# The own group's comparison in an expert choice: a table of raised probabilities, built by GpSimd in the loop, in place of a test for equality

## The chip, the cores and the metric

The kernel runs on the 8 cores of one Trainium2 chip, with no exchange between them. The metric is the device time of the slowest core in microseconds (us), as the median of several runs. The engines are TensorE (PE, matmuls), VectorE (DVE), ScalarE (ACT), GpSimd (POOL) and SyncE (SP, which issues the DMAs). Each works through its own instructions in the order in which they are written; they wait for each other through semaphores.

## What is computed

The input x holds 32 sequences of 32 tokens with 128 features. Four layers follow on each other; the change is in the first one, in the choice of tokens by experts:

```python
# L0: attention over 16 heads, then
tok = x.reshape(-1, d)                          # 1024 tokens
gate = jax.nn.softmax(tok @ Wgate.T, axis=-1)   # 8 experts
k_cap = bs // E                                 # 128 tokens for each expert
vals, idx = jax.lax.top_k(gate.T, k_cap)
g = _ln(tok[idx_flat], mlp_g, mlp_b)            # and only these pass the expert
y = (gelu(g @ fc1s[e].T + b1s[e]) @ fc2s[e].T + b2s[e]) * w
tok = tok.at[idx_flat].add(y)
```

L1 and L2 are layers with a shift, a scale and a gate from the condition vector and small two-matmul networks; L3 is attention within each sequence over its first 20 tokens, in two directions.

A token of an expert is among the 128 highest exactly when fewer than 128 of the 1024 tokens stand ahead of it. One stands ahead if its probability is higher, or if it is equal and its index is lower. The kernel counts these instead of sorting.

## The kernel before

Each core owns 4 sequences (128 tokens, group 0 in its own order) and writes only their output. For the count it needs the gate probabilities of all 1024 tokens, so every core computes the attention and the gate logits of all 8 groups of 128 tokens. This is the loop over `i` from 0 to 8 (`G` = 8) on each engine, software-pipelined: round `i` makes queries and keys of group `i`, transposes them and computes the scores of group `i-1`, and the softmax and gate logits of group `i-2`. One round takes about 11 us. Behind the loop comes the expert stage, in which TensorE runs the first and second matmuls of the 8 experts for the core's own tokens (`expert_first`, line 1223, `expert_second`, line 1239), ScalarE their activation (line 509), VectorE bias and weighted sum. Then come four small networks and the graph attention, one short dependent step after another.

The order of instructions on every engine is written by hand. What bears on the change:

- `gate_logits(n)` (lines 737 and 740) and `gate_probs(n)` (lines 748 to 761) on VectorE make the probabilities `prob` for a batch of groups: batch 0 is groups 0 to 2 and is ready in round 5, batch 1 groups 3 to 5 in round 8, groups 6 and 7 follow singly. `padj` is `prob`, raised by the tiny factor 1 + TIE for those groups whose tokens stand ahead of the core's own ones.
- In round 5 TensorE spreads the own probabilities along the free axis and ScalarE copies them to `own_p` (in the memory of `wout_nat`): [128, 8 experts, 128 own tokens].
- `compare(g)` on VectorE (line 765) writes the marks `cmp[:, g]`: own probability lower than that of the partition's token of group `g`. It is run for groups 0 to 7; 0 at the end of round 6, 1 early in round 7, 2 in round 8, the others behind the loop.
- `same` (VectorE, line 868, at the end of round 8) marks own tokens of equal probability, and GpSimd multiplies it by the triangle `tri` (line 423), which keeps the pairs in which the partition's token has the lower index. Both lie in the memory of `wv`, which is free after round 2.
- TensorE counts: `count(marks)` (line 1212) runs 8 matmuls with a column of ones. Between the experts it counts six groups of `cmp`, then `same_before`, and later the last two groups. From the count VectorE makes the weights of the experts (`wgt`, line 911), which the sum over the experts waits for.
- Other work that the steps speak of: on VectorE the maximum of the scores (line 714), the scores less the maximum (line 721), the sum over the exponential (line 725), the sum of squares `ss` over `sq` (line 684), the scaling of queries and keys (line 692) and the sum into x (line 859), behind which TensorE transposes the last group (line 1039). On ScalarE the exponential of the scores (line 493), that of the gate (line 503) and the logarithm for the root (line 465). On GpSimd the division of the softmax (line 357), once a round, and three instructions for `aoff` (lines 410 to 414), which is read behind the experts.
- TensorE's `folded_values(7)` (line 1062) waits for `gsub` of group 6, which VectorE makes (line 740) behind comparison 3.

Of the kernel before, what the change touches and what calls it, by code (L numbers as in the profile page):

```python
# [21 lines left out]
BF16 = mybir.dt.bfloat16  # L22
I32 = mybir.dt.int32
U8 = mybir.dt.uint8
ALU = mybir.AluOpType
# [3 lines left out]
P = 128  # L29
# [56 lines left out]
def build(nc, T):  # L86
    with ExitStack() as ctx:
# [47 lines left out]
        def row(name):  # L135
# [45 lines left out]
        cmp = sb("cmp", [P, G, E, P], BF16)  # L181
        same, same_before = (wv[:, j * E * P // 2:(j + 1) * E * P // 2].bitcast(BF16).rearrange("p (e t) -> p e t", e=E)
                             for j in range(2))
        wgt = sb("wgt", [P, E])
# [96 lines left out]
            "gate_step gsub_done gexp_done prob_done padj_done")  # L281
        own_mm, own_copied, cmp_done, same_done, before_done, count_mm, wgt_done = sems(
            "own_mm own_copied cmp_done same_done before_done count_mm wgt_done")
        stat2, vpe2_done, rstd2_done, xnm_done, g_mm, gT_done = sems("stat2 vpe2_done rstd2_done xnm_done g_mm gT_done")
# [52 lines left out]
        def _(pool):  # L337
# [32 lines left out]
            for i in range(2, G + 1):  # L370
# [36 lines left out]
                if i == 6:  # L407

                    pool.wait_ge(amask_done, 1)
                    PS(aoff[:, :], amask[:, :], -NEG, NEG, ALU.mult, ALU.add).then_inc(aneg_done, 1)  # L410
                    pool.wait_ge(vb_done, 1)
                    PS(vb[:, :], vb[:, :], row("b_bias"), 0.0, ALU.add, ALU.add).then_inc(aneg_done, 1)
                    pool.wait_ge(aneg_done, 2)
                    PT(aoff[:, :], aoff[:, :], vb[:, :], ALU.add).then_inc(aoff_done, 1)
# [6 lines left out]

            pool.wait_ge(same_done, 1)
            PT(same_before[:, :, :], same[:, :, :], tri.unsqueeze(1).to_broadcast([P, E, P]), ALU.mult).then_inc(before_done, 1)

# [221 lines left out]
        def _(dve):  # L646
# [116 lines left out]
            def compare(g):  # L763

                V.tensor_tensor(cmp[:, g, :, :], own_p[:, :, :], over(padj[:, g, :], E, P), ALU.is_lt).then_inc(cmp_done, 1)  # L765

# [19 lines left out]
            for i in range(G + 1):  # L786
# [15 lines left out]
                if 2 <= i + 1 < G:  # L802
                    normalize(i + 1)
                if i == G - 1:
                    compare(1)
                if i == G:
# [33 lines left out]
                if 2 <= i < 2 + GB:  # L840
# [3 lines left out]
                    for b in (i - 2,):  # L844
                        bs = slice(N * b, N * (b + 1))
                        V.transpose(attnT_own[bs, :, bs], by_head(attn_own[bs, :])).then_inc(own_T, 1)
                if i == 6:
                    dve.wait_ge(own_copied, 2)
                    compare(0)
# [14 lines left out]
                if i == G:  # L864
                    copy_u4(G - 2)
                    compare(2)
                    gate_probs(1)
                    V.tensor_tensor(same[:, :, :], own_p[:, :, :], over(prob[:, 0, :], E, P), ALU.is_equal).then_inc(same_done, 1)

# [135 lines left out]
        def _(pe):  # L1005
# [314 lines left out]
            for e in range(3, E):  # L1320
                if e == 3:

                    pe.wait_ge(gsub_done, 4)
                    pe.wait_ge(cmp_done, COUNTED)
                    for g in range(COUNTED):
                        count(cmp[:, g, :, :], first=(g == 0))
                    pe.wait_ge(before_done, 1)
                    count(same_before)
                if e == HELD:
                    for g in range(COUNTED, G - 1):  # L1330
                        pe.wait_ge(cmp_done, g + 1)
                        count(cmp[:, g, :, :])
                    pe.wait_ge(cmp_done, G)
                    count(cmp[:, G - 1, :, :], last_one=True).then_inc(count_mm, 1)
                expert_second(e)
                if e + 3 < E:
                    expert_first(e + 3)
# [167 lines left out]
```

## Time and profile before

| | |
|---|---|
| median of 3 runs | 155.53 us (154.76 to 155.66) |
| the profiled execution | 155.57 us |
| span of its slowest core (5) | 153.8 us |
| spans of the 8 cores | 150.2 to 153.8 us |
| mean granted clock, cores 0, 3, 4 | 0.989, 0.989, 0.978 |
| mean granted clock, the others | 0.998 to 1.000 |
| PE busy | 136.8 us (89%) |
| DVE busy | 117.4 us (76%) |
| ACT busy | 110.7 us (72%) |
| POOL busy | 32.8 us (21%) |

The span goes from the first to the last instruction of a core; the time of an execution holds a little more around it. The granted clock is TensorE's, as a share of full speed. In the rows below, times are us from the start of the span, the second number is the duration, and "[1.65 <-DVE gsub L740]" says that the engine stood idle for 1.65 us before the row and what ended that. Neighbouring instructions of an engine overlap a little, so the distance from start to start is less than the duration. The names are those of the memory written and read (`out<-in`). All rows are of core 5, where nothing else is said.

### The profile page before, as it was taken

What the parts mean: (1) busy time and instruction counts of PE and PEld (TensorE: products, weight loads), DVE (VectorE), ACT (ScalarE), POOL (GpSimd) and SP (SyncE); (2) the same over time, 40 slices, a digit from 0 to 9 for tenths busy, and PEclk for the clock granted to TensorE, in tenths of its full rate; (3) what the DMA queues carried; (4) which work ended last, traced back from release to release, by engine and by line L of the source; (5) the groups of instructions that cost most, each with busy time, mean ns of one, the idle gap of its engine ahead of it and who ended that gap; (6) DMA issues with size and microseconds to landing.
All of it is one profiled execution on the core that took longest, in us unless ns stands there. A gap on an engine that the chain in (4) does not pass through costs nothing.

```text
span 153.8 us, 4907 instructions; the slowest of 8 cores (150.2 to 153.8 us)
## 1 busy us (share of the span) xinstructions
PE 136.8 (89%) x1956; PEld 98.4 (64%) x1956; DVE 117.4 (76%) x265; ACT 110.7 (72%) x248; POOL 32.8 (21%) x59
## 2 busy tenths in 40 slices
PE   7699699999999999887899978886999999989982
PEld 5376285875655657446468556775999776666741
DVE  0364998996998998999999998899986823434493
ACT  3101599798799889599799795798899487776270
POOL 1202890302017042049250021115000101110000
PEclk9999999999999999999999999999999999999999
DMA  5699989900170610802700000000000000000000
GB/s 98 156 364 382 321 253 314 227 25 4 15 261 5 228 45 4 258 19 27 257 0 4 4 0 4 0 4 0 4 4 2 2 4 0 0 0 0 4 0 21
DMA packets 3919, 12.77 MB, mean 83 GB/s; under 512 B 692, under 2 KB 1208, under 8 KB 3640
## 3 DMA queue, kind: packets, MB, share of 16 engines
q1 hardware_dynamic: 3896, 12.45, 27.0%
q8 instruction: 16, 0.26, 0.7%
q14 instruction: 7, 0.06, 0.1%
HBM read 12.38 MB, written 0.07 MB: 81 GB/s over the span
## 4 chain that ended last, share of the span: by engine, by line
PE 45%; DVE 23%; issue 14%; ACT 12%; DMA 3%; POOL 1%; SPq 0%; ACTq 0%; DVEq 0%; POOLq 0%
PE PS_ALL L1026 7%; PE PS_ALL L1019 6%; PE PS_ALL L1239 4%; DVE ss L684 4%; PE PS_ALL L1252 4%; ACT sq L459 3%; PE PS_ALL L1039 3%; DVE qkn L692 3%; DVE cmp L765 3%; DMA x<-in_x 3%; ACT kT L487 3%; DVE smx L721 3%; PE PS_ALL L1223 2%; DVE mx L714 2%; PE PS_ALL L1373 2%
## 5 line engine op out<-in xcount | busy, mean ns | idle before, releaser
L1026 PE MATMUL PS_ALL<-wqk,hT 128*128 128x512 f32 x64 | 31.9, 599 | 1.5 <-DVE wqk L678 1.5
L684 DVE TENSOR_REDUCE ss<-sq 128x8 f32<-128x512 f32 x32 | 21.3, 680 | 4.0 <-ACT sq L459 3.7
L692 DVE TENSOR_TENSOR qkn<-PS_ALL,rstd 128x512 f32<-128x512 f32 x32 | 21.9, 686 | 2.3 <-ACT rstd L471 2.0
L459 ACT ACTIVATE sq<-PS_ALL 128x512 f32<-128x512 f32 x32 | 18.2, 591 | 4.6 <-PE PS_ALL L1026 4.3
L1039 PE MATMUL PS_ALL<-early,qkn 128*128 128x128 f32 x128 | 18.6, 277 | 1.4 <-DVE qkn L692 0.7
L1039 PEld LDWEIGHTS PS_ALL<-early,qkn 128*128 128x128 f32 x128 | 14.6, 143 | 7.7 <-issue 4.0
L487 ACT ACTIVATE kT<-PS_ALL,early 64x512 f32<-64x512 f32 x24 | 18.3, 766 | 0.1
L357 POOL TENSOR_TENSOR smx<-smx,rden 128x512 f32<-128x512 f32 x6 | 6.3, 1047 | 42.3 <-DVE rden L728 42.3
L1026 PEld LDWEIGHTS PS_ALL<-wqk,hT 128*128 128x128 f32 x64 | 10.3, 191 | 5.8 <-issue 3.6
L1019 PE MATMUL PS_ALL<-fc,early 128*128 128x256 f32 (+3 forms) x40 | 13.5, 440 | 0.0
L465 ACT ACTIVATE vpe<-ss,eps 128x8 f32<-128x8 f32 x32 | 9.5, 298 | 4.7 <-DVE ss L684 4.3
L479 ACT ACTIVATE qT<-PS_ALL,early 128x512 f32<-128x512 f32 x16 | 11.7, 773 | 1.1 <-PE PS_ALL L1039 1.0
L765 DVE TENSOR_TENSOR cmp<-wout_nat,padj 128x1024 bf16<-128x1024 f32 x8 | 10.5, 1320 | 0.1
L1049 PE MATMUL PS_ALL<-kT,qT 128*32 128x64 f32 x512 | 9.1, 221 | 0.4 <-ACT kT L487 0.4
L1049 PEld LDWEIGHTS PS_ALL<-kT,qT 128*32 128x32 f32 x512 | 7.7, 110 | 2.1 <-issue 1.1
L509 ACT ACTIVATE hid<-PS_ALL,early 128x128 f32<-128x128 f32 x32 | 8.9, 380 | 0.1
L1223 PE MATMUL PS_ALL<-gT,fc 128*128 128x128 f32 x64 | 8.7, 281 | 0.3 <-issue 0.3
L493 ACT ACTIVATE smx<-smx 128x512 f32<-128x512 f32 x8 | 5.1, 632 | 5.2 <-DVE smx L721 5.2
L1239 PE MATMUL PS_ALL<-fc,hid 128*128 128x128 f32 x64 | 8.7, 282 | 0.1
L1223 PEld LDWEIGHTS PS_ALL<-gT,fc 128*128 128x128 f32 x64 | 7.7, 191 | 0.7 <-issue 0.5
L1019 PEld LDWEIGHTS PS_ALL<-fc,early 128*128 128x128 f32 x40 | 6.4, 193 | 2.5 <-issue 1.9
L431 POOL TENSOR_TENSOR fxg<-x,gbias 128x128 f32<-128x128 f32 x4 | 1.8, 453 | 28.9 <-DVE x L928 16.2
(212 smaller groups left out, 270.4 us busy)
## 6 DMA issues: line engine op xcount, KB each, us to landing
fc<-in_fc SPq DMA_DIRECT2D x8, 512.0 KB, 5.5
mid_sb<-in_mid SPq DMA_DIRECT2D x1, 1666.0 KB, 16.1
rows_sb<-in_rows SPq DMA_DIRECT2D x1, 1286.0 KB, 20.1
wqk<-in_wqk SPq DMA_DIRECT2D x4, 256.0 KB, 7.7
mid_sb<-in_mid SPq DMA_DIRECT2D x1, 512.0 KB, 8.7
wout_nat<-in_wout_nat SPq DMA_DIRECT2D x1, 512.0 KB, 7.7
wv_nat<-in_wv_nat SPq DMA_DIRECT2D x1, 512.0 KB, 8.6
wv<-in_wv SPq DMA_DIRECT2D x1, 512.0 KB, 9.7
```

What stands on the lines that cost most here:

```text
L459: AC(sq[:, c % 2, :], qk_bank(c), ACT.Square).then_inc(sq_done, 1)
L479: AC(qT[:, rs, :], heads_bank(g, r).rearrange("p (r t) -> p r t", r=4), ACT.Identity, scale=col("qn_g"), bias=col("qn_b")).then_inc(t_copi ...
L487: last = AC(kT[hs, rs, :, par, :], heads_bank(g, r)[hs, :].rearrange("p (r b t) -> p r b t", r=4, t=N), ACT.Identity, scale=col("kn_g")[hs ...
L684: V.tensor_reduce(ss[:, 8 * c:8 * (c + 1)], sq[:, c % 2, :].rearrange("p (h d) -> p h d", d=HD), AX.X, ALU.add).then_inc(ss_done, 1)
L692: V.tensor_tensor(heads(qkn[:, cs]), heads(qk_bank(c)), over(rstd[:, 8 * c:8 * (c + 1)], 8, HD), ALU.mult).then_inc(qkn_done, 1)
L765: V.tensor_tensor(cmp[:, g, :, :], own_p[:, :, :], over(padj[:, g, :], E, P), ALU.is_lt).then_inc(cmp_done, 1)
L1019: M(out[:, 0:width], ident, fc1[:, 0, 0:width], start=True, stop=True, skip_group_check=True)
L1026: M(qk_bank(c), hT[:, P * g:P * (g + 1)], wqk[:, CH * c:CH * (c + 1)], start=True, stop=True).then_inc(qk_mm, 1)
L1039: last = TR(heads_bank(g, r)[:, P * j:P * (j + 1)], qkn[:, CH * r + P * j:CH * r + P * (j + 1)], ident)
L1049: last = M(S0[bs, :].rearrange("p (u r m) -> p u r m", u=2, m=N)[:, :, r, :], qT[:, r, bs], kT[:, r, b, :, :], start=True, stop=True)
L1223: last = M(bank(e % NQ)[:, P * c:P * (c + 1)], fc1[:, e, P * c:P * (c + 1)], gT[:, :], start=True, stop=True)
L1239: last = M(out_bank(e)[:, 0:D], hid[:, e % NHID, c, :], fc2[:, e, c, :], start=(c == 0 and e < E - 1), stop=(c == DC - 1))
```

## The change

GpSimd gets three instructions in round 6: `ptie` is the own group's probability times TIE, `ordered` is the triangle times `ptie`, and then that plus the probability, for each partition token, expert and own token. So a probability is raised exactly where the partition's token has the lower index. `compare(0)` reads this table in place of `padj[:, 0]`; equal ones with the lower index then count as higher. It stands at the end of round 7 now, and the wait for `own_p` moves to `compare(1)`. The test for equality, its product with the triangle on GpSimd, the wait for it on TensorE and its 8 counting matmuls are gone.

```diff
-        same, same_before = (wv[:, j * E * P // 2:(j + 1) * E * P // 2].bitcast(BF16).rearrange("p (e t) -> p e t", e=E)
-                             for j in range(2))
+        ptie = sb("ptie", [P, E])
+        ordered = wv[:, :].rearrange("p (e t) -> p e t", e=E)
...
                 if i == 6:
 
+                    pool.wait_ge(prob_done, 1)
+                    PS(ptie[:, :], prob[:, 0, :], TIE, 0.0, ALU.mult, ALU.add).then_inc(ptie_done, 1)
+                    pool.wait_ge(v_mm, 2)
+                    pool.wait_ge(ptie_done, 1)
+                    PT(ordered[:, :, :], tri.unsqueeze(1).to_broadcast([P, E, P]), over(ptie[:, :], E, P), ALU.mult).then_inc(ordered_done, 1)
+                    pool.wait_ge(ordered_done, 1)
+                    PT(ordered[:, :, :], ordered[:, :, :], over(prob[:, 0, :], E, P), ALU.add).then_inc(ordered_done, 1)
+
                     pool.wait_ge(amask_done, 1)
...
-            pool.wait_ge(same_done, 1)
-            PT(same_before[:, :, :], same[:, :, :], tri.unsqueeze(1).to_broadcast([P, E, P]), ALU.mult).then_inc(before_done, 1)
...
             def compare(g):
 
-                V.tensor_tensor(cmp[:, g, :, :], own_p[:, :, :], over(padj[:, g, :], E, P), ALU.is_lt).then_inc(cmp_done, 1)
+                if g == 0:
+                    dve.wait_ge(ordered_done, 2)
+                V.tensor_tensor(cmp[:, g, :, :], own_p[:, :, :], over(padj[:, g, :], E, P) if g else ordered[:, :, :],
+                                ALU.is_lt).then_inc(cmp_done, 1)
...
                 if i == G - 1:
+                    dve.wait_ge(own_copied, 2)
                     compare(1)
...
-                if i == 6:
-                    dve.wait_ge(own_copied, 2)
+                if i == 7:
                     compare(0)
...
                     gate_probs(1)
-                    V.tensor_tensor(same[:, :, :], own_p[:, :, :], over(prob[:, 0, :], E, P), ALU.is_equal).then_inc(same_done, 1)
...
                         count(cmp[:, g, :, :], first=(g == 0))
-                    pe.wait_ge(before_done, 1)
-                    count(same_before)
```

VectorE at the seam of rounds 6 and 7 and at the end of round 7, before (`qkn` is the scaling of queries and keys, `mx` the maximum of the scores, `st` and `mv` the statistics of x):

```order
L692 TENSOR_TENSOR qkn<-PS_ALL,rstd 128x512
L765 TENSOR_TENSOR cmp<-wout_nat,padj 128x1024
L714 TENSOR_REDUCE mx<-PS_ALL 128x16
L692 TENSOR_TENSOR qkn<-PS_ALL,rstd 128x512
L721 TENSOR_TENSOR smx<-PS_ALL,mx 128x512
L765 TENSOR_TENSOR cmp<-wout_nat,padj 128x1024
L684 TENSOR_REDUCE ss<-sq 128x8
...
L692 TENSOR_TENSOR qkn<-PS_ALL,rstd 128x512
L859 TENSOR_TENSOR x<-x,PS_ALL 128x128
L861 BN_STATS st<-x 128x6
```

The same places of VectorE after the change, with the line numbers of the changed kernel:

```order
L698 TENSOR_TENSOR qkn<-PS_ALL,rstd 128x512
L720 TENSOR_REDUCE mx<-PS_ALL 128x16
L698 TENSOR_TENSOR qkn<-PS_ALL,rstd 128x512
L727 TENSOR_TENSOR smx<-PS_ALL,mx 128x512
L773 TENSOR_TENSOR cmp<-wout_nat,padj 128x1024
L690 TENSOR_REDUCE ss<-sq 128x8
...
L698 TENSOR_TENSOR qkn<-PS_ALL,rstd 128x512
L773 TENSOR_TENSOR cmp<-wout_nat,wv 128x1024
L868 TENSOR_TENSOR x<-x,PS_ALL 128x128
L870 BN_STATS st<-x 128x6
```

The first comparison of these rows has moved from ahead of `mx` to ahead of the sum into x, and reads the table in `wv`.

VectorE at the end of round 8 and behind the loop, before:

```order
L761 TENSOR_TENSOR padj<-prob,pstep 128x24
L868 TENSOR_TENSOR wv<-wout_nat,prob 128x1024
L714 TENSOR_REDUCE mx<-PS_ALL 128x16
L721 TENSOR_TENSOR smx<-PS_ALL,mx 128x512
L765 TENSOR_TENSOR cmp<-wout_nat,padj 128x1024
L737 TENSOR_REDUCE gmax<-PS_ALL 128x1
L740 TENSOR_TENSOR gsub<-PS_ALL,gmax 128x8
```

The same place after the change:

```order
L767 TENSOR_TENSOR padj<-prob,pstep 128x24
L720 TENSOR_REDUCE mx<-PS_ALL 128x16
L727 TENSOR_TENSOR smx<-PS_ALL,mx 128x512
L773 TENSOR_TENSOR cmp<-wout_nat,padj 128x1024
L743 TENSOR_REDUCE gmax<-PS_ALL 128x1
L746 TENSOR_TENSOR gsub<-PS_ALL,gmax 128x8
```

The write to `wv`, which is the test for equality, is gone and nothing takes its place.

GpSimd from round 6 to the end, before:

```order
L357 TENSOR_TENSOR smx<-smx,rden 128x512
L410 TENSOR_SCALAR aoff<-amask 128x40
L412 TENSOR_SCALAR vb<-vb,rows_sb 128x40
L414 TENSOR_TENSOR aoff<-aoff,vb 128x40
L357 TENSOR_TENSOR smx<-smx,rden 128x512
L418 TENSOR_SCALAR vpe<-mv 128x1
L420 TENSOR_TENSOR rstd<-vpe,neghalf 128x1
L357 TENSOR_TENSOR smx<-smx,rden 128x512
L423 TENSOR_TENSOR wv<-wv,consts_b 128x1024
```

And after the change:

```order
L357 TENSOR_TENSOR smx<-smx,rden 128x512
L410 TENSOR_SCALAR ptie<-prob 128x8
L413 TENSOR_TENSOR wv<-consts_b,ptie 128x1024
L415 TENSOR_TENSOR wv<-wv,prob 128x1024
L418 TENSOR_SCALAR aoff<-amask 128x40
L420 TENSOR_SCALAR vb<-vb,rows_sb 128x40
L422 TENSOR_TENSOR aoff<-aoff,vb 128x40
L357 TENSOR_TENSOR smx<-smx,rden 128x512
L426 TENSOR_SCALAR vpe<-mv 128x1
L428 TENSOR_TENSOR rstd<-vpe,neghalf 128x1
L357 TENSOR_TENSOR smx<-smx,rden 128x512
```

One product of 128x1024 goes at the end; two instructions of 128x1024 and a small one come in behind the division of round 6, ahead of the three for `aoff`.

## Rows read from the trace of the kernel before

**Rows 1.** The chain of work that ended last, two pieces: start, us, what.
```profile
105.40 1.95 DVE cmp L765
...
107.78 0.46 PE PS_ALL L1062 x29
```

**Rows 2.** Timeline of DVE, last round and behind the loop: start, us, what.
```profile
102.86 1.22 DVE L868 TENSOR_TENSOR wv<-wout_nat,prob 128x1024 bf16<-128x1024 f32 x1
103.99 0.68 DVE L714 TENSOR_REDUCE mx<-PS_ALL 128x16 f32<-128x512 f32 x1
104.71 0.69 DVE L721 TENSOR_TENSOR smx<-PS_ALL,mx 128x512 f32<-128x512 f32 x1
105.32 2.04 DVE L765 TENSOR_TENSOR cmp<-wout_nat,padj 128x1024 bf16<-128x1024 f32 x1
...
107.47 0.17 DVE L740 TENSOR_TENSOR gsub<-PS_ALL,gmax 128x8 f32<-128x8 f32 x1
...
107.75 0.68 DVE L725 TENSOR_REDUCE den<-smx 128x16 f32<-128x512 f32 x1
...
112.90 0.17 DVE L740 TENSOR_TENSOR gsub<-PS_ALL,gmax 128x8 f32<-128x8 f32 x1
```

**Rows 3.** Timeline of PE in the expert stage.
```profile
104.97 1.16 PE L1223 MATMUL PS_ALL<-gT,fc 128*128 128x128 f32 x8
107.78 0.46 PE L1062 MATMUL PS_ALL<-w_u,hT 128*32 128x32 f32 x32 [1.65 <-DVE gsub L740]
...
113.13 1.35 PE L1212 MATMUL PS_ALL<-consts_b,cmp 128*128 128x1 bf16 x48
114.34 0.34 PE L1212 MATMUL PS_ALL<-consts_b,wv 128*128 128x1 bf16 x8
```

**Rows 4.** Timeline of ACT in the expert stage.
```profile
106.33 0.63 ACT L493 ACTIVATE smx<-smx 128x512 f32<-128x512 f32 x1
107.67 0.21 ACT L503 ACTIVATE gsub<-gsub 128x8 f32<-128x8 f32 x1 [0.71 <-DVE gsub L740]
...
109.19 1.14 ACT L509 ACTIVATE hid<-PS_ALL,early 128x128 f32<-128x128 f32 x4
```

**Rows 5.** Timeline of DVE, seam of rounds 6 and 7, and end of round 7.
```profile
83.63 1.22 DVE L765 TENSOR_TENSOR cmp<-wout_nat,padj 128x1024 bf16<-128x1024 f32 x1
84.76 0.68 DVE L714 TENSOR_REDUCE mx<-PS_ALL 128x16 f32<-128x512 f32 x1
...
86.55 1.21 DVE L765 TENSOR_TENSOR cmp<-wout_nat,padj 128x1024 bf16<-128x1024 f32 x1
...
94.56 0.28 DVE L859 TENSOR_TENSOR x<-x,PS_ALL 128x128 f32<-128x128 f32 x1
```

**Rows 6.** Timeline of ACT in round 7.
```profile
86.67 0.63 ACT L493 ACTIVATE smx<-smx 128x512 f32<-128x512 f32 x1 [0.54 <-DVE smx L721]
...
88.40 0.30 ACT L465 ACTIVATE vpe<-ss,eps 128x8 f32<-128x8 f32 x1 [0.43 <-DVE ss L684]
```

**Rows 7.** Timeline of POOL, round 6 and the product with the triangle.
```profile
78.05 1.05 POOL L357 TENSOR_TENSOR smx<-smx,rden 128x512 f32<-128x512 f32 x1 [4.22 <-DVE rden L728]
79.19 0.22 POOL L410 TENSOR_SCALAR aoff<-amask 128x40 f32<-128x40 f32 x1
...
80.03 0.27 POOL L414 TENSOR_TENSOR aoff<-aoff,vb 128x40 f32<-128x40 f32 x1
...
104.15 2.12 POOL L423 TENSOR_TENSOR wv<-wv,consts_b 128x1024 bf16<-128x1024 bf16 x1 [3.47 <-DVE wv L868]
```

**Rows 8.** Line 684: instances, shortest, median and longest in ns.
```profile
L684 DVE TENSOR_REDUCE ss<-sq x32: 652/685/687, 15.7 to 93.4; 128x8 f32<-128x512 f32 x32
```

**Rows 9.** PE on core 4, and 106 to 109 us on cores 4 and 5: us, busy, clock.
```profile
106.19 0.46 PE L1062 MATMUL PS_ALL<-w_u,hT 128*32 128x32 f32 x32 [1.66 <-DVE gsub L740]
...
core 4: us, PE busy (x), PEclk, DMA share, GB/s
106.00:109.00 3.00, 2.81 (x44) 0.63 0.03 5
...
core 5: us, PE busy (x), PEclk, DMA share, GB/s
106.00:109.00 3.00, 1.35 (x41) 1.00 0.02 5
```

More of the change, by code:

```diff
@@ L281, in build @@
             "gate_step gsub_done gexp_done prob_done padj_done")
-        own_mm, own_copied, cmp_done, same_done, before_done, count_mm, wgt_done = sems(
-            "own_mm own_copied cmp_done same_done before_done count_mm wgt_done")
+        own_mm, own_copied, cmp_done, ptie_done, ordered_done, count_mm, wgt_done = sems(
+            "own_mm own_copied cmp_done ptie_done ordered_done count_mm wgt_done")
         stat2, vpe2_done, rstd2_done, xnm_done, g_mm, gT_done = sems("stat2 vpe2_done rstd2_done xnm_done g_mm gT_done")
```

## The prediction

> **What bounds the kernel now.** I read four views, in this order: the chain of work that ended last, the timelines of the engines over the last round of the loop and the expert stage behind it, the timeline around the seam of rounds 6 and 7, and the other cores.
>
> The chain says where the removed and moved work can count. Just before the expert stage it lies on VectorE: 1.95 us of a comparison, then TensorE takes over at 107.78 with line 1062 [rows 1]. From there to the end of the experts the chain is almost only TensorE. VectorE's timeline shows what comes before: the test for equality (line 868, 1.22 us from 102.86), the maximum and the subtraction of the last group, comparison 3 at 105.32, and `gsub` at 107.47, for which TensorE waits [rows 2]. TensorE stood idle for 1.65 us at that place [rows 3]. So VectorE is what is waited for there, and the change takes an instruction out of exactly this stretch. The reader should see two more things in [rows 2]. Comparison 3 took 2.04 us; comparisons of the same shape took 1.21 and 1.22 [rows 5]. And GpSimd's product with `tri` (line 423) ran from 104.15 to 106.27 [rows 7], over its start. The subtraction at 104.71, which reads PSUM, lay wholly inside that product and took 0.69 us as always [rows 2].
>
> **Step 1, the table on GpSimd.** Three instructions are added after the division of round 6, which ends at 79.10 [rows 7]. The small one I price like line 410, 0.22 us, with its gap: 79.19 to about 79.5. For an instruction of 128x1024 in float32 no row exists. From the nearest: the division is float32 128x512 with 1.05 us, so 2.1 us at twice the size; the bfloat16 product of 128x1024 took 2.12 us [rows 7]. Below: 1.9 us, if some of those 1.05 us is a fixed cost. Above: 4.24 us, if the bytes counted and not the elements. I take 2.12, since both rows meet there. The table is then done at 79.5 + 0.1 + 2 x 2.12 = 83.8. The three `aoff` instructions behind it took from 79.19 to 80.30 [rows 7], 1.1 us, so GpSimd is free at about 84.9. The next division is due one round after that at 78.05, so behind 88; `aoff` is read by TensorE far behind the experts. What hides the table is thus an idle GpSimd. VectorE's work of that time reads PSUM or has one input in SBUF: the sum over `sq`, from SBUF, was never longer than 0.687 us in 32 instances, whatever GpSimd did beside it [rows 8]. Price: 0, as long as the table ends ahead of comparison 1, which I put at 86.55 - 1.13 = 85.42.
>
> **Step 2, comparison 0 moves one round.** It leaves the end of round 6 (83.63) and stands at the end of round 7, ahead of the sum into x at 94.56 [rows 5]. What it frees is the distance to the next start, 84.76 - 83.63 = 1.13 us; what it costs at the new place is the same 1.13 us. They cancel only if all of round 7 moves forward. VectorE had hardly a wait there, but ScalarE takes turns with it. ScalarE waited for VectorE 0.54 us ahead of its exponential at 86.67 and 0.43 us ahead of its logarithm at 88.40 [rows 6]; behind these it is busy. It can come forward by the 0.97 us of these waits and no more, and the later sums of squares on VectorE follow ScalarE. So 1.13 - 0.97 = 0.16 us is lost: the sum into x, on which the first transposes of the last round wait, comes 0.16 us later. Ends: 0, if VectorE's own order decides, and 1.13, if round 7 does not move at all. I take 0.16. The comparison now reads a full float32 table instead of a broadcast one; an equal number of elements, so I leave it at 1.22 us.
>
> **Step 3, the equality test goes.** In the last round 103.99 - 102.86 = 1.13 us of VectorE are freed, and comparison 3 gets its 2.04 - 1.22 = 0.82 us back, since the product on GpSimd is gone too [rows 2, 5]. `gsub` comes 1.95 us earlier, at 105.52. TensorE can use at most its idle 1.65 us: its expert matmuls from 104.97 have to end first [rows 3].
>
> The Trainium skill ("SBUF — State Buffer", "Who interferes with whom") has it that a VectorE instruction with two SBUF inputs and a GpSimd instruction that reads SBUF exclude each other, whichever came first. Comparison 3 would by that have waited from 105.32 until 106.27, 0.95 us, where the row shows 0.82; the trace agrees within the overlap of neighbouring instructions. By the rule 2.08 instead of 1.95 us would be freed, and the sum would stay, for the reason in the next step.
>
> **Step 4, what is late next.** ScalarE. Its last exponential began at 106.33 right behind a table load and took 0.63 us, to 106.96; VectorE's input for it had been ready since 105.4, so it does not move [rows 2, 4]. VectorE's sum over it (107.75) can come at 106.98, not 105.8: 0.77 us earlier [rows 2]. The small exponential on ScalarE waited for `gsub` for 0.71 us at 107.67, and is now free at 106.98, so the experts' activations from 109.19 come 0.69 us earlier [rows 4]. From the sum VectorE works without a pause up to the last `gsub` (112.90), so this comes 0.77 us earlier, and TensorE, which starts to count at 113.13 behind it, at 112.36 [rows 2, 3]. Of the 1.95 us some 1.2 are spent in this second wait.
>
> **Step 5, counting.** TensorE did 48 counting matmuls from 113.13 to 114.34, 25 ns each; the 8 of the removed table cost 0.20 us [rows 3]. The wait on GpSimd's product cost nothing there, as it had ended at 106.27. The count releases the weights and with them the sum over the experts, so this goes on to the end of the stage. After it the stages are a chain of short steps that only shifts.
>
> **Sum.** 0.77 + 0.20 - 0.16 = 0.81 us earlier. The profiled execution took 155.57 us with a span of 153.8 us, so 1.8 us lie outside it; its time stands 0.04 us above the median of the runs shown, 155.53. The forecast is 155.57 - 0.81 = 154.8 us.
>
> The other cores change this little. On core 4 TensorE stood idle for 1.66 us at the same place and the granted clock fell behind that to 0.63 on average over 106 to 109 us, between its levels of 2.4 and 1.2 GHz, where core 5 was granted full speed after the same wait [rows 9]. With that idle time shorter it could be spared the fall. It is not the slowest core here, so the sum takes nothing for it; in an execution in which such a core ends last it is a gain on top, and the reason why my range reaches further down than up.
>
> **Rivals.**
> A. The whole stretch moves. If ScalarE's exponential is not what binds behind the maximum, TensorE gets all of its 1.65 us: 155.57 - 1.65 - 0.20 + 0.16 = 153.9 us. For it: TensorE's idle time is real and the chain names VectorE alone. Against: ScalarE was busy without a gap up to 106.96 [rows 4]. 0.15.
> B. Comparison 0 is not paid back. If round 7 does not come forward, 1.13 us take the place of 0.16: 155.57 - 0.97 + 1.13 = 155.7 us, no change. For it: VectorE and ScalarE hand work to and fro in each round. Against: the two waits of ScalarE [rows 6]. 0.10.
> C. Slower: the table is not ready in time. If float32 costs GpSimd 4.24 us an instruction, the table ends at 79.5 + 8.5 = 88.0 us, and comparison 1, due at 85.42, is held up as comparison 3 was: 2.6 us later, and nothing hides it, since the sums of squares of round 7 stand behind it. 155.57 - 0.81 + 2.6 = 157.4 us. It decides from the point where one of the two instructions takes over 2.96 us. Against: the 1.05 us of the division [rows 7]. 0.07. By the rule of the Trainium skill named above it is the instruction that comes first that keeps the other out for its whole length, which is this mechanism.
>
> **How the numbers follow.** The forecast has 0.68, A 0.15, B 0.10, C 0.07. About 1% (1.6 us) is what a measurement of this kernel can tell from no change. The forecast (-0.5%) and B are within it; A is at -1.1% and faster; C at +1.2% is slower. 0.03 of the forecast's share goes to faster, for the cores whose clock fell: 0.18 faster, 0.75 within 1%, 0.07 slower. The range takes in A (153.9, and 0.3 for the clock) and B (155.7, and 0.2 for the spread of the runs): 153.6 to 155.9 us. C is left out.
>
> **What would show it.** In the changed profile: comparison 3 at 1.22 us; `gsub` near 105.7; ScalarE's small exponential without a wait, right behind the large one; VectorE idle for about 1 us ahead of its sum over the exponential; the counting near 112.5 and in 1.21 us; the table's two instructions at about 2.1 us each, ended by 84; comparison 1 at 1.22 us; the sum into x at 94.7. The forecast is wrong if the table's instructions take 3 us or more, if comparison 1 or 0 is longer than 1.3 us, if the sum into x comes more than 0.4 us later, or if the counting begins over 1.2 us earlier.

## The result

Medians of 8 runs each on one chip: 155.49 us before (154.69 to 155.66), 154.06 us after (153.51 to 154.66). The medians differ by 1.43 us. The ratio is 0.9917, with a 95% interval from 0.9889 to 0.9945: 1.29 us less (0.86 to 1.73), just inside the 1% that a measurement can tell from no change. The forecast was 154.8 us, 0.81 us less, with 153.6 to 155.9 as the range. The ratios, and the mean core spans of the experiments below, are taken over the fast executions alone, which are those within 1.5% of the fastest of their kernel and without a die at a lower clock, while the medians hold all of them; over all executions the differences of the mean spans would come out up to 0.6 us from those listed.

The profiled execution after took 154.23 us, with a span of 152.4 us on its slowest core, which is core 5 again. Its page begins like this (busy us, share of the span, instructions):

```profile
span 152.4 us, 4893 instructions; the slowest of 8 cores (149.2 to 152.4 us)
## 1 busy us (share of the span) xinstructions
PE 136.3 (89%) x1948; PEld 98.1 (64%) x1948; DVE 115.9 (76%) x264; ACT 110.7 (73%) x248; POOL 34.7 (23%) x61
```

and the view of all cores has (span, mean granted clock):

```profile
core 0: 149.7 us, clock 0.999
core 1: 149.2 us, clock 0.998
...
core 5: 152.4 us, clock 0.978
```

Absolute starts can't be compared between two cores or two executions: the last `qkn` of round 6 starts between 79.43 and 83.03 us on the 8 cores before, and between 79.38 and 81.26 after. So I measure from points that every core passes: first from that `qkn` (q) to the sum into x (x), which holds the seam of the rounds and all of round 7, then from x to what follows it. These rows are core 0 after, a core whose clock stayed at 0.999. VectorE (start, us, what, and in brackets the idle time ahead of it) answers to [rows 5], [rows 2] and behind it to the weights:

```profile
79.95 0.68 DVE L698 TENSOR_TENSOR qkn<-PS_ALL,rstd 128x512 f32<-128x512 f32 x1
...
82.34 1.22 DVE L773 TENSOR_TENSOR cmp<-wout_nat,padj 128x1024 bf16<-128x1024 f32 x1
...
90.34 1.21 DVE L773 TENSOR_TENSOR cmp<-wout_nat,wv 128x1024 bf16<-128x1024 f32 x1
91.48 0.28 DVE L868 TENSOR_TENSOR x<-x,PS_ALL 128x128 f32<-128x128 f32 x1
...
101.09 1.21 DVE L773 TENSOR_TENSOR cmp<-wout_nat,padj 128x1024 bf16<-128x1024 f32 x1
...
102.42 0.17 DVE L746 TENSOR_TENSOR gsub<-PS_ALL,gmax 128x8 f32<-128x8 f32 x1
...
103.91 0.69 DVE L731 TENSOR_REDUCE den<-smx 128x16 f32<-128x512 f32 x1 [1.11 <-ACT smx L499]
...
109.06 0.17 DVE L746 TENSOR_TENSOR gsub<-PS_ALL,gmax 128x8 f32<-128x8 f32 x1
...
114.74 0.17 DVE L919 SCALAR_TENSOR_TENSOR wgt<-PS_ALL,prob 128x8 f32<-128x8 f32 x1 [0.98 <-PE PS_ALL L1220]
```

Comparison 3 (at 101.09) takes 1.21 us instead of 2.04, and VectorE stands idle for 1.11 us ahead of the sum `den`, where it had no idle time before. ScalarE, which answers to [rows 4, 6]:

```profile
82.46 0.59 ACT L465 ACTIVATE sq<-PS_ALL 128x512 f32<-128x512 f32 x1
82.93 0.64 ACT L499 ACTIVATE smx<-smx 128x512 f32<-128x512 f32 x1
83.45 0.77 ACT L493 ACTIVATE kT<-PS_ALL,early 64x512 f32<-64x512 f32 x1
84.19 0.30 ACT L471 ACTIVATE vpe<-ss,eps 128x8 f32<-128x8 f32 x1
...
103.24 0.63 ACT L499 ACTIVATE smx<-smx 128x512 f32<-128x512 f32 x1
103.78 0.20 ACT L509 ACTIVATE gsub<-gsub 128x8 f32<-128x8 f32 x1
103.99 1.28 ACT L602 ACT_TABLE_LOAD   x1
105.29 1.14 ACT L515 ACTIVATE hid<-PS_ALL,early 128x128 f32<-128x128 f32 x4
```

Neither exponential waits any longer, nor does the logarithm at 84.19: the waits of 0.54, 0.43 and 0.71 us are gone. TensorE, which answers to [rows 3]:

```profile
91.81 1.09 PE L1047 MATMUL PS_ALL<-early,qkn 128*128 128x128 f32 x8 [1.75 <-DVE x L868]
...
102.97 0.46 PE L1070 MATMUL PS_ALL<-w_u,hT 128*32 128x32 f32 x32
...
109.29 1.35 PE L1220 MATMUL PS_ALL<-consts_b,cmp 128*128 128x1 bf16 x48
110.50 1.14 PE L1247 MATMUL PS_ALL<-fc,hid 128*128 128x128 f32 x8
```

The idle 1.65 us for `gsub` are gone (line 1070 has no wait), and the 8 extra counting matmuls are gone. But an idle time that the prediction did not look for has grown: 1.75 us ahead of the transposes that wait for the sum into x. The same place in the kernel before, core 5:

```profile
94.89 1.09 PE L1039 MATMUL PS_ALL<-early,qkn 128*128 128x128 f32 x8 [0.63 <-DVE x L859]
```

GpSimd, which answers to [rows 7]:

```profile
74.98 1.05 POOL L357 TENSOR_TENSOR smx<-smx,rden 128x512 f32<-128x512 f32 x1 [4.21 <-DVE rden L734]
76.11 0.20 POOL L410 TENSOR_SCALAR ptie<-prob 128x8 f32<-128x8 f32 x1
76.46 1.90 POOL L413 TENSOR_TENSOR wv<-consts_b,ptie 128x1024 f32<-128x1024 bf16 x1
78.43 1.90 POOL L415 TENSOR_TENSOR wv<-wv,prob 128x1024 f32<-128x1024 f32 x1
...
80.73 0.45 POOL L420 TENSOR_SCALAR vb<-vb,rows_sb 128x40 f32<-128x40 f32 x1
```

The table is ready at 80.33, 5.4 us behind the start of the division, and comparison 1 starts 2.01 us later, at 82.34.

The intervals, in us, each the difference of two starts, on a core whose clock stayed up (core 1 of each profile):

| | x - q | gsub of group 6 - x | den - x | gsub of group 7 - x | weights - x |
|---|---|---|---|---|---|
| before | 11.54 | 12.91 | 13.19 | 18.34 | 24.21 |
| after | 11.54 | 10.95 | 12.44 | 17.59 | 23.27 |
| difference | 0.00 | -1.96 | -0.75 | -0.75 | -0.94 |
| forecast | +0.16 | -1.95 | -0.77 | -0.77 | -0.97 |

(The forecast's row is its own terms, with x as the origin: 0.77 and 0.20 for the weights.) From x to the end of the last instruction it is 59.24 us before and 58.28 after on this core, 0.96 less.

### The profile page after: what moved, and what is told of

Same layout as the page of the kernel before. It is cut to its first block, busy times and chain, and to the rows that moved or that the text cites. A ratio compares the mean times of both kernels' runs of the same rounds, so it can differ in the third digit from the quotient of the medians.

```text
span 152.4 us, 4893 instructions; the slowest of 8 cores (149.2 to 152.4 us)
## 1 busy us (share of the span) xinstructions
PE 136.3 (89%) x1948; PEld 98.1 (64%) x1948; DVE 115.9 (76%) x264; ACT 110.7 (73%) x248; POOL 34.7 (23%) x61
## 3 DMA queue, kind: packets, MB, share of 16 engines
q1 hardware_dynamic: 3896, 12.45, 26.6%
## 4 chain that ended last, share of the span: by engine, by line
PE 50%; DVE 15%; ACT 15%; issue 11%; DMA 5%; POOL 1%; SPq 1%; ACTq 0%; DVEq 0%
PE PS_ALL L1034 9%; PE PS_ALL L1027 6%; DMA wqk<-in_wqk 5%; PE PS_ALL L1047 5%; PE PS_ALL L1231 4%; PE PS_ALL L1247 4%; PE PS_ALL L1057 3%; DVE ss L690 3%; ACT kT L493 2%; ACT sq L465 2%; PE PS_ALL L1379 2%; DVE qkn L698 2%; ACT aT L504 2%; PE PS_ALL L1354 2%; DVE mx L720 1%
## 5 line engine op out<-in xcount | busy, mean ns | idle before, releaser
L1034 PE MATMUL PS_ALL<-wqk,hT 128*128 128x512 f32 x64 | 33.5, 622 | 2.7 <-DVE hT L672 1.9
L1047 PE MATMUL PS_ALL<-early,qkn 128*128 128x128 f32 x128 | 19.4, 285 | 2.5 <-DVE x L868 1.8
L1047 PEld LDWEIGHTS PS_ALL<-early,qkn 128*128 128x128 f32 x128 | 15.5, 148 | 8.8 <-issue 3.8
L773 DVE TENSOR_TENSOR cmp<-wout_nat,padj 128x1024 bf16<-128x1024 f32 x7 | 8.5, 1220 | 0.1
L1231 PEld LDWEIGHTS PS_ALL<-gT,fc 128*128 128x128 f32 x64 | 8.3, 204 | 0.1
```

What stands on the lines that cost most here:

```text
L1034: M(qk_bank(c), hT[:, P * g:P * (g + 1)], wqk[:, CH * c:CH * (c + 1)], start=True, stop=True).then_inc(qk_mm, 1)
L1047: last = TR(heads_bank(g, r)[:, P * j:P * (j + 1)], qkn[:, CH * r + P * j:CH * r + P * (j + 1)], ident)
L1231: last = M(bank(e % NQ)[:, P * c:P * (c + 1)], fc1[:, e, P * c:P * (c + 1)], gT[:, :], start=True, stop=True)
```

## The experiments

The last column below is the mean span over all 8 cores and over the executions that the ratio uses. It doesn't ask which core happened to start late. The difference is against the kernel before in the executions on the same chip: 151.44 us for the first four rows, 151.48 for the next four and 151.91 for the last two. The medians of the kernel before there are 155.11, 155.08 and 155.49 us.

| kernel | median us | ratio to before [95%] | x - q | den - x | weights - x | mean core span (difference) |
|---|---|---|---|---|---|---|
| before_again | 155.73 | 1.0057 [1.0003, 1.0111] | 11.53 | 13.20 | 24.23 | 151.62 (+0.18) |
| round6 | 154.61 | 0.9991 [0.9952, 1.0030] | 11.53 | 12.43 | 23.27 | 150.51 (-0.93) |
| slack | 152.81 | 0.9885 [0.9823, 0.9948] | 10.40 | 12.43 | 23.27 | 149.41 (-2.03) |
| no_test | 154.31 | 0.9969 [0.9924, 1.0014] | 11.54 | 12.43 | 23.27 | 150.46 (-0.98) |
| after_again | 153.86 | 0.9949 [0.9913, 0.9985] | 11.53 | 12.43 | 23.26 | 150.38 (-1.10) |
| filler | 153.89 | 0.9961 [0.9919, 1.0004] | 11.53 | 12.43 | 23.26 | 150.51 (-0.97) |
| late_product | 155.44 | 1.0043 [1.0011, 1.0076] | 11.53 | 12.43 | 24.11 | 152.24 (+0.76) |
| late_table | 155.11 | 1.0015 [0.9967, 1.0062] | 12.56 | 12.43 | 23.27 | 151.52 (+0.04) |
| slack_side | 152.26 | 0.9802 [0.9718, 0.9886] | 10.40 | 12.43 | 23.26 | 149.25 (-2.66) |
| after_side | 153.61 | 0.9856 [0.9805, 0.9908] | 11.53 | 12.43 | 23.27 | 150.47 (-1.44) |

The three intervals inside a trace are those of cores whose clock stayed up; they agree within 0.02 us from core to core and from chip to chip. (before_again was compared with before itself and came out at 1.0057, with an interval that just leaves out 1; so ratios closer than half a per cent say little, and the intervals inside the traces say more.)

**before_again.** The kernel before, unchanged, beside the next three.

> The kernel before, unchanged, for its cores and clocks over several executions. Theory (the clock makes the rest of the gain): behind the sum into x some cores of each profile reach the weights 24.2 us after it and others, whose granted clock fell, 25.5 to 25.7 us; the slowest core is often one of these. Rival (the rest is scatter of the start): all cores need 24.2 us, and the spans differ only by when round 6 ends.

The intervals came out as in the first profile. On three of the 8 cores (1, 2 and 6) the granted clock fell behind the wait for `gsub`, and the weights came at 25.52 to 25.58 us behind x instead of 24.23. Core 1, TensorE's timeline, and then the window from 104 to 108 us:

```profile
104.49 0.61 PE L1062 MATMUL PS_ALL<-w_u,hT 128*32 128x32 f32 x32 [1.65 <-DVE gsub L740]
105.03 2.08 PE L1239 MATMUL PS_ALL<-fc,hid 128*128 128x128 f32 x8
```
```profile
core 1: us, PE busy (x), PEclk, DMA share, GB/s
104.00:108.00 4.00, 3.51 (x46) 0.58 0.02 4
```

Eight matmuls of the second network take 2.08 us here; at full clock eight took 1.14 us (core 0 after, line 1247, shown above). 0.58 is an average over the window, between the levels of 2.4 and 1.2 GHz.

**round6.** Is it the move of comparison 0 that counts, or the loss of the test? Here the comparison with the table stands where it stood before.

```diff
                 if i == G - 1:
-                    dve.wait_ge(own_copied, 2)
                     compare(1)
...
-                if i == 7:
+                if i == 6:
+                    dve.wait_ge(own_copied, 2)
                     compare(0)
```

> The changed kernel with comparison 0 (against the table) at the end of round 6 again. Theory: the move costs the slowest core nothing by itself (from the end of round 6 to the sum into x 11.5 us either way), but it made TensorE wait 1.76 instead of 0.63 us for that sum, and five cores of eight lost clock behind that. So here: 11.5 us again, TensorE's wait back at 0.6 us, full clock from 92 to 100 us on all cores, weights 23.3 us behind the sum on all cores, and the time 0 to 0.4 us below that of the change. Rival (the fall of the clock has nothing to do with the wait): as many cores fall as with the change, same time. If the table is late, comparison 0 waits for GpSimd and the 11.5 us grow.

All three intervals equal those of the change, on all 8 cores, and the mean core span is within 0.13 us of that of after_again, on another chip. So the move itself is worth nothing, in either direction, and my 0.16 us are not there. On none of the 8 cores did the clock fall behind x, as expected. But the time went against the theory, which had put it below that of the change: the median is 154.61 us, 0.50 below that of the kernel before and above both 154.06 and 153.86 of the change, and the ratio is 0.9991. The mean core span fell by 0.93 us all the same. The median is that of the slowest of 8 cores, which do not pass q at the same time, and the interval of the ratio (0.9952 to 1.0030) is as wide as the effect. What makes a core late here is in part a fall of the clock long before the change: core 4, the slowest, was granted 0.51 from 13 to 20 us and came to x at 95.0 us, core 3 was granted 1.00 there and came at 90.9. Over the nine profiles in which nothing ahead of x differs in length (all but slack, slack_side and late_table), the 15 cores with a fall between 7 and 15 us reach x at 93.1 us on average and the other 57 at 91.6, and the slowest core is one of the 15 in six of the nine. What the move does change is TensorE's wait, seen in core 0:

```profile
92.68 1.09 PE L1047 MATMUL PS_ALL<-early,qkn 128*128 128x128 f32 x8 [0.62 <-DVE x L868]
```

0.62 us instead of 1.75: with comparison 0 at the end of round 6, everything of round 7 on TensorE comes 1.13 us later and VectorE's sum into x doesn't. So the 1.13 us that the move frees reach TensorE as idle time in front of x, no more.

**slack.** If VectorE has 1.11 us of idle time ahead of `den`, comparison 0 fits there for next to nothing, and the rounds lose it.

```diff
-                if i == 7:
-                    compare(0)
...
             with_bias(0)
+            compare(0)
             denominator(G - 1)
```

> The changed kernel with comparison 0 in the gap in which VectorE waits for the last exponential (1.23 us idle there). Theory (round 7 is bound by VectorE, and the last stretch by ScalarE): the end of round 6 to the sum into x falls from 11.5 to 10.4 us, the sum over the exponential comes as before 12.4 us behind it, TensorE's wait for x is 0.6 us, and the time is 1.1 to 1.4 us below that of the change, near 152.8 us. Rival (ScalarE or TensorE bind round 7): 11.5 falls by less than 0.5 us. Rival (VectorE binds the last stretch too): 12.4 grows by 1.1 us and nothing is won.

x - q fell to 10.40, by 1.13 us, and nothing behind x moved. VectorE on core 1:

```profile
90.22 0.28 DVE L866 TENSOR_TENSOR x<-x,PS_ALL 128x128 f32<-128x128 f32 x1
...
99.85 1.21 DVE L773 TENSOR_TENSOR cmp<-wout_nat,padj 128x1024 bf16<-128x1024 f32 x1
...
101.46 1.22 DVE L773 TENSOR_TENSOR cmp<-wout_nat,wv 128x1024 bf16<-128x1024 f32 x1
102.67 0.69 DVE L731 TENSOR_REDUCE den<-smx 128x16 f32<-128x512 f32 x1
```

The second comparison lies between `gsub` and `den`, and `den` starts 12.45 us behind x, as it does after the change. The idle time that the change made is filled by the work that the change had only moved. It has the lowest time of all kernels here, 2.03 us less than before in the mean span.

**no_test.** Only the test for equality, its product and its 8 counting matmuls are left out of the kernel before.

```diff
-            pool.wait_ge(same_done, 1)
-            PT(same_before[:, :, :], same[:, :, :], tri.unsqueeze(1).to_broadcast([P, E, P]), ALU.mult).then_inc(before_done, 1)
...
-                    V.tensor_tensor(same[:, :, :], own_p[:, :, :], over(prob[:, 0, :], E, P), ALU.is_equal).then_inc(same_done, 1)
...
-                    pe.wait_ge(before_done, 1)
-                    count(same_before)
```

> The kernel before without the test for equality, its product on GpSimd and its 8 counting matmuls, so that of equal probabilities within the own group none is counted; comparison 0 stays in round 6 against padj and there is no table. Theory: the whole gain is in this removal, the table and the move are worth nothing: 11.5 us to the sum into x, weights 23.3 us behind it on all cores, time that of the change or up to 0.4 us less. Rival (the move or the table brings a part): weights later than 23.4 us, or over 0.5 us above the change.

It leaves the order of equal probabilities within the own group uncounted. It has all the intervals of the change on all 8 cores, and from x to the end 58.28 us on average, as a full-clock core has after the change. The table, its three instructions on GpSimd and the move together cost or gain nothing that these intervals show; the mean spans are 150.46 us here and 150.38 for after_again, on another chip.

**after_again.** The changed kernel on another chip, beside the next three.

> The changed kernel, unchanged, on the chip of the other runs of this call. Theory: on cores of full clock the intervals stay (end of round 6 to the sum into x 11.5 us, from there to the weights 23.3); TensorE waits 1.76 us for the sum into x on every core, and about half of the cores or more show a lower clock right behind it, which costs them 0.2 to 0.5 us up to the weights. Rival (the fall there was chance in one execution): at most one core in eight shows it.

The intervals held on the cores of full clock. On four of the 8 cores the clock fell, now behind the wait for x, and their weights came at 23.33 to 23.86 us instead of 23.26. It is the same in the first profile after, here core 7: TensorE at the wait, and the window around it.

```profile
92.44 1.85 PE L1047 MATMUL PS_ALL<-early,qkn 128*128 128x128 f32 x8 [1.77 <-DVE x L868]
```
```profile
core 7: us, PE busy (x), PEclk, DMA share, GB/s
92.00:96.00 4.00, 3.56 (x46) 0.58 0.00 0
```

The 8 transposes take 1.85 us instead of 1.09.

**filler.** Does ScalarE's exponential bind, or VectorE? An extra comparison, whose result comparison 7 overwrites, stands where the test for equality stood. If VectorE bound, `den` would come 1.13 us later.

```diff
+                if g == G - 1:
+                    dve.wait_ge(spare_done, 1)
...
                     gate_probs(1)
+                    V.tensor_tensor(cmp[:, G - 1, :, :], own_p[:, :, :], over(prob[:, 0, :], E, P), ALU.is_lt).then_inc(spare_done, 1)
```

> The changed kernel with one more comparison (its result is overwritten) at the place of the removed test, ahead of the last maximum: VectorE's 1.13 us are back, GpSimd's product, the overlap with it and the counting are not. Theory (ScalarE binds there): gsub of group 6 comes 1.1 us later, VectorE's wait ahead of the last sum over the exponential shrinks from 1.23 to about 0.1 us, and the sum and the weights come within 0.1 us of where the change has them, 12.4 and 23.3 us behind the sum into x. Rival A (VectorE binds): both come 1.1 us later.

`gsub` came 1.13 us later (12.08 behind x), and neither `den` nor the weights moved. VectorE's timeline on core 0, and then TensorE's:

```profile
98.93 1.22 DVE L880 TENSOR_TENSOR cmp<-wout_nat,prob 128x1024 bf16<-128x1024 f32 x1
...
102.71 0.17 DVE L747 TENSOR_TENSOR gsub<-PS_ALL,gmax 128x8 f32<-128x8 f32 x1
...
103.06 0.69 DVE L732 TENSOR_REDUCE den<-smx 128x16 f32<-128x512 f32 x1
```
```profile
103.03 0.46 PE L1074 MATMUL PS_ALL<-w_u,hT 128*32 128x32 f32 x32 [0.83 <-DVE gsub L747]
```

So an instruction as long as the test costs nothing in its place, if comparison 3 is not stretched from 1.21 to 2.04 us: those 0.82 us alone bring `den` to where ScalarE holds it (0.75 us earlier), and the 1.13 us of the test come on top and are not used. TensorE's idle 0.83 us here did not delay the weights either.

**late_product.** The reverse: the test and its product stay, and only the overlap with comparison 3 goes, as the product waits for that comparison.

```diff
             pool.wait_ge(same_done, 1)
+            pool.wait_ge(cmp_done, 4)
```

> The kernel before, in which GpSimd's product with the triangle waits until comparison 3 is done. Theory (the two excluded each other): comparison 3 takes 1.22 instead of 2.04 us, gsub of group 6 comes 0.8 us earlier, but the sum over the exponential only 0.4 to 0.8 us earlier, as ScalarE's exponential is next, and the weights by as much. Rival (comparison 3 was slow for another reason): still 2.0 us.

Core 2, VectorE's timeline and then GpSimd's:

```profile
102.25 1.21 DVE L766 TENSOR_TENSOR cmp<-wout_nat,padj 128x1024 bf16<-128x1024 f32 x1
...
103.91 0.69 DVE L726 TENSOR_REDUCE den<-smx 128x16 f32<-128x512 f32 x1
...
104.95 1.33 DVE L896 TENSOR_TENSOR smx<-smx,rden 128x512 f32<-128x512 f32 x1
```
```profile
103.61 2.13 POOL L424 TENSOR_TENSOR wv<-wv,consts_b 128x1024 bf16<-128x1024 bf16 x1 [5.99 <-DVE cmp L766]
```

Comparison 3 is back at 1.21 us and `den` comes 0.77 us earlier, as expected. But the weights gained only 0.1 us instead of what I had written: the product now lies over VectorE's scaling of the exponential, which reads two inputs from SBUF as the comparison does, and held that up from 0.68 to 1.33 us. The cost went to the next such instruction. The mean span is even 0.76 us above before, and the trace shows through what. On cores 1, 3 and 5 the clock fell behind the counting, and the weights came 25.73 to 25.75 us behind x; from 113 to 116 us core 1 was granted 0.53 on average, and eight matmuls of the second network took 1.70 us. On the other five cores it is 59.11 to 59.13 us from x to the end, 0.1 less than before. Of its 80 core spans 61 have a clock under 0.994, against 88 of 192 for the kernel before on the same chip. TensorE has two shorter idle times here, 0.83 us for the first `gsub` and 0.52 us for the second; why the clock falls more often no run tells.

**late_table.** Rival C made to happen: the `aoff` instructions stand ahead of the table, and its first product runs twice.

```diff
...
+                    PT(ordered[:, :, :], tri.unsqueeze(1).to_broadcast([P, E, P]), over(ptie[:, :], E, P), ALU.mult).then_inc(extra_done, 1)
+                    pool.wait_ge(extra_done, 1)
                     PT(ordered[:, :, :], tri.unsqueeze(1).to_broadcast([P, E, P]), over(ptie[:, :], E, P), ALU.mult).then_inc(ordered_done, 1)
```

> The changed kernel with the three aoff instructions and one more product (overwritten by the next) ahead of the table, so that the table's last instruction lies over the start of comparison 1 by about 1.0 us. Mechanism of rival C: comparison 1 takes 2.0 to 2.2 instead of 1.21 us, and the whole of round 7 behind it, so the sum into x, comes 0.8 to 1.0 us later (11.5 becomes 12.4). Rival (they do not exclude each other in this pairing, or there is slack behind comparison 1): it stays at 1.2 us, or the sum into x stays at 11.5.

GpSimd's timeline on core 0, and then VectorE's:

```profile
81.32 1.90 POOL L424 TENSOR_TENSOR wv<-wv,prob 128x1024 f32<-128x1024 f32 x1
```
```profile
82.05 2.25 DVE L776 TENSOR_TENSOR cmp<-wout_nat,padj 128x1024 bf16<-128x1024 f32 x1
```

Comparison 1 waits inside its own 2.25 us until GpSimd ends at 83.22 and then takes its usual time (83.22 + 1.22 = 84.44; the row ends at 84.30). It lost 1.03 us and x - q grew by the same 1.03: nothing in round 7 hides it. Against the changed kernel on the same chip the median is 1.25 us and the mean span 1.14 us higher. Rival C's mechanism is real, and it was the 1.90 us of each table instruction that kept it away, with 2.0 us to spare.

**slack_side and after_side.** The best kernel and the changed one side by side on a third chip.

> Comparison 0 in the gap again, this time beside the changed kernel on one chip. Theory: every core of full clock needs 10.4 us from the end of round 6 to the sum into x and 23.3 from there to the weights, 1.13 us less in all than with the change, so the time is 1.0 to 1.4 us below that of the change and 2.0 us or more below the kernel before. Rival (the earlier gain was this chip's or chance): under 0.5 us below the change.

> The changed kernel beside the one with comparison 0 in the gap. Theory: 11.5 and 23.3 us on cores of full clock, a ratio to the kernel before of 0.990 to 0.995. Rival (the first measurement of the change, 0.9917, was lucky): a ratio above 0.996.

152.26 against 153.61 us, 1.35 us apart, and 1.22 us in the mean spans: the 1.13 us of x - q again. The changed kernel's ratio was better than I had written, 0.9856. In three comparisons the same change gave 0.9917, 0.9949 and 0.9856. The intervals of the last two do not even meet (0.9913 to 0.9985, and 0.9805 to 0.9908), so a chip or a session adds some tenths of a per cent of its own.

## Why the prediction came out as it did

Step 1, the table on GpSimd, held. Each instruction took 1.90 us, not 2.12, and the price was 0, as no comparison was stretched. late_table shows the price when the cover is gone.

Step 2, comparison 0 moved at a cost of 0.16 us, failed: that term measured 0, as x - q is 11.54 us both times. I had let ScalarE come forward by its two waits of 0.54 and 0.43 us, 0.97 in all. Measured back from x, its exponential stands 8.55 us ahead on core 0 after (91.48 - 82.93), where it stood 7.89 ahead (94.56 - 86.67 [rows 5, 6]), and the logarithm follows it by 1.26 us, not 1.73 (88.40 - 86.67). These are 0.66 and 0.47, together 1.13, all that the comparison freed. The waits shown are counted from the end of the instruction before, but an instruction that follows without a wait overlaps it: the exponential at 82.93 starts 0.12 us before the row ahead of it ends (82.46 + 0.59), the logarithm at 84.19 0.03 us before (83.45 + 0.77). 0.97 + 0.15 makes 1.12. So a closed wait is worth somewhat more than the number in brackets. It is the same at TensorE's wait for `gsub`: 1.65 us in brackets, and the row behind it starts 13.22 us behind x before and 11.50 after (core 1), 1.72 us sooner. This is worked out from the rows; no run took it apart.

Step 3, the equality test goes, held in its size: `gsub` came 1.96 us earlier (1.95), comparison 3 took 1.21 us. And TensorE's wait of 1.65 us was gone.

Step 4, ScalarE is late next, held: `den` came 0.75 us earlier (0.77) and VectorE waited 1.11 us ahead of it (written: about 1). filler shows it directly, and puts an end to rival A, in which VectorE's whole stretch would have counted. A's time of 153.9 us is nearer to the median of 154.06 than the forecast's 154.8 is, but by coincidence: of the 1.65 us that A counts, `den` and the weights show 0.75. Rival B fell with step 2: comparison 0 was paid back in full. Rival C didn't arise, as its mechanism needs a later table.

Step 5, counting, held: the 56 matmuls became 48, and the weights, counted from x, gained 0.19 us on top of `den`.

The sum. The terms that I wrote give 0.81 us; without the 0.16 they are 0.97, and the trace has 0.96 on the core of full clock. The mean core span fell by 1.10 us on one chip and by 1.44 on another. The interval of the first measurement, from 0.86, takes in 0.97 and leaves out 0.81. What lies above 0.97 I had called a gain on top, from the clock. The traces show a small part of it. A fall behind the wait for `gsub` cost 1.3 to 1.4 us before, as it hit the experts' matmuls on which the end waits (core 0 before: weights 25.53 us behind x, a full-clock core 24.21). It came on 5 of 16 profiled cores, and on none of the 24 after the change. There the clock fell behind the wait for x instead, on 11 of 24, and cost 0.07 to 0.6 us up to the weights. With the wait for `gsub` gone the costly fall is gone too, and the longer wait for x, which comparison 0 brings at its new place, has a cheap one behind it; round6, slack and no_test, which have neither wait, show no fall at either place on 32 cores. From x to the end the profiled cores took 59.66 us before and 58.56 after on average, 1.10 less, so the falls make some 0.14 us of the mean. The rest of the 1.43 us is not settled. It holds the scatter of the cores at q, which the early falls told of at round6 make in part, and round6 and no_test, without a fall behind either wait, were no faster than the change.

What I had not seen at all is TensorE's wait for x, 0.63 us before and 1.75 after. I had followed the freed 1.13 us through ScalarE and VectorE only. TensorE had come forward too, and its transposes then waited for an x that comparison 0 stands ahead of. Of the signs to look for, "the sum into x at 94.7" could not be read at all, as the starts scatter more (on core 5 it came at 92.79).

## What to carry to other kernels

Price freed time only up to the next engine's wait: of 1.96 us here 0.75 counted. Then look for the idle time which the change leaves behind and put optional work into it; slack did that with one moved call and gained more than the change itself. An instruction that holds up another engine through SBUF is not cured by moving it (late_product): look first whether the next place is free of such instructions.

## What the runs showed of the hardware

GpSimd took 1.90 us for 128x1024 with float32 out, and 2.12 us for the same shape in bfloat16 throughout [rows 7]; I had expected the wider type to be no faster. The operands differ as well, so the rows don't set the type apart.

The hold works in both directions. In round6 VectorE's comparison 0 ran from 81.42 to 82.64 us on core 0, and a tiny GpSimd instruction that started inside it took 1.34 us instead of 0.45 (row of `vb` in the profile after, above); it was 1.34 or 1.35 us on all 8 cores. VectorE, then GpSimd:

```profile
81.42 1.22 DVE L773 TENSOR_TENSOR cmp<-wout_nat,wv 128x1024 bf16<-128x1024 f32 x1
```
```profile
81.60 1.34 POOL L420 TENSOR_SCALAR vb<-vb,rows_sb 128x40 f32<-128x40 f32 x1
```

The Trainium skill ("SBUF — State Buffer", "Who interferes with whom") has it that whichever of the two comes first keeps the other out, and this row, comparison 1 in late_table and the scaling in late_product (0.68 to 1.33 us) all agree with it. Each of the three ended about 0.15 us sooner than the end of the holder plus its own usual time.

Idle times of 1.65 and 1.76 us on TensorE were followed by a fall of the granted clock on some cores and not on others of the same execution: 5 of 16 before, 11 of 24 after, and behind the same wait for x 2 of 8 in filler and 5 of 8 in late_table. An idle time of 0.62 to 0.65 us ahead of the transposes, with no other behind it, was followed by none on 32 cores. In late_product three shorter ones (0.63, 0.83 and 0.52 us) came ahead of a fall on 3 of 8. What tells the cores apart is open.

One shift stays unexplained. From the weights to the statistics of x behind the expert stage (`fst`, ahead of the four networks) the kernel before takes 3.63 us and the changed one 3.46, and from there to the end 31.39 and 31.55; the two nearly cancel. round6 has 3.63 as before, no_test 3.46 as after.
